# Two transformer layers with a mixture of experts: routing batch by batch into fixed expert regions, 16 expert tiles inside the batches, expert outputs added to the result by scatters, and query and key parts stored as six rows

## What was changed

Routing is done for each batch inside the scheduled order: each expert owns a fixed region of rows in DRAM, a running count gives each token its row, and four indirect DMAs for each token tile scatter its rows and, beside them, a small record with the token's number and weight. From the counts of the first three batches a table of 16 full tiles is made; these early tiles are jobs of the scheduler too. The other 55 tiles follow behind the batches. W1 is loaded for each tile from DRAM instead of being held in SBUF. The base of the result lies in DRAM, and each tile's output, already weighted, is added to it by an indirect DMA that accumulates, each waiting for the one before; one copy then moves the sum into the output. The parts of q and k are written as six rows side by side (three DMAs instead of one for each piece) and read back by one DMA instead of four. The scheduler counts ScalarE's changes of function kind and has other weights, and the buffers are laid out anew.

```diff
--- before.py
+++ after.py
...
+NE, HID = 8, 1024
+HC = HID // P
+NTT = B * TT
+TILES = 2 * NTT + NE - 1
+EARLY = 16
+REG = B * T + P
+DUMMY = NE * REG
+MW = 5
...
+    for t in range(TT):
+        jobs.append(job("pool", "send", b, t, cost=5.2, lag=2.5, after=[("route", b)]))
+    if b == B - 2:
+        jobs.append(job("dve", "early_tiles", cost=3.5, after=[("route", b)]))
+    if b == B - 1:
+        jobs.append(job("dve", "late_tiles", cost=5.0, after=[("route", b)]))
+        for e in range(NE):
+            jobs.append(job("pool", "pad", e, cost=1.1, lag=2.5, after=[("late_tiles",)]))
...
+def tile_jobs():
+
+    last = 2 * B * GROUPS - 1
+    jobs = []
+    for e in range(NE):
+        jobs.append(job("sp", "w2_in", e, cost=0.1, lag=6.0, after=[("w2_in", e - 1)] if e else
+                        [("vc", B - 1, 3), ("qk2", B - 1, 7), ("ln4", B - 1, 1), ("send", B - 2, TT - 1), ("base_out", B - 2)]))
+    jobs.append(job("sp", "consts_in", cost=0.2, lag=5.0, after=[("w2_in", NE - 1), ("score", last - 1, NSTEP - 1, HG - 1)]))
+
+    def get(j):
+        after = [("consts_in",), ("early_tiles",)] + [("xturn", j - 2)] * (j > 1) + [("put", j - 8)] * (j > 7)
+        jobs.append(job("sp", "x_get", j, cost=0.2, lag=2.4, after=after))
+
...
+    for j in range(EARLY):
+        if j + 2 < EARLY:
+            get(j + 2)
+            turn(j + 2)
+            weights(j + 2)
+        if j + 1 < EARLY:
+            up(j + 1)
+        down(j)
+        if j + 1 < EARLY:
+            gain(j + 1)
...
-        parts_d = nc.dram_tensor("parts_d", [2, 2, D, NPART, T], BF16).ap()
-        base_d = nc.dram_tensor("base_d", [B, T, D], F32).ap()
-        flat_d = nc.dram_tensor("flat_d", [B, T, D], F32).ap()
-        xs_d = nc.dram_tensor("xs_d", [SLOTS, D], F32).ap()
-        ys_d = nc.dram_tensor("ys_d", [SLOTS, D], F32).ap()
+        parts_d = nc.dram_tensor("parts_d", [2, 2, CHUNKS, D, ROWS6, BANK], BF16).ap()
+        acc_d = nc.dram_tensor("acc_d", [2 * B * T, D], F32).ap()
+        xs_d = nc.dram_tensor("xs_d", [DUMMY + P, D], F32).ap()
+        mt_d = nc.dram_tensor("mt_d", [DUMMY + P, MW], F32).ap()
...
-                sp.dma_start(parts_d[i % 2, k, m * P:(m + 1) * P, :, half * BANK:(half + 1) * BANK],
-                             split_in[i % 2][1][:, u % 4]).then_inc(s_pout[i % 2][u % 4], 16)
+                dst, parts = parts_d[i % 2, k, half, m * P:(m + 1) * P], split_in[i % 2][1][:, u % 4]
+                for at, first, n in ((0, 0, NPART), (NPART, 1 - k, 2), (NPART + 2, part_at(k, 0), 1)):
+                    sp.dma_start(dst[:, at:at + n], parts[:, first:first + n]).then_inc(s_pout[i % 2][u % 4], 16)
...
-                    cols = slice(half * BANK, (half + 1) * BANK)
                     for k, dst in ((0, qs[slot]), (1, ks[slot])):
-                        rows_of = parts_d[i % 2, k, g * w:(g + 1) * w]
-                        sp.dma_start(dst[0:NPART * HD, half],
-                                     rows_of[:, :, cols].rearrange("(g d) n t -> (d n) g t", d=HD))\
+                        sp.dma_start(dst[0:STACK, half],
+                                     parts_d[i % 2, k, half, g * w:(g + 1) * w].rearrange("(g d) n t -> (d n) g t", d=HD))\
                           .then_inc(s_stack[slot][half], 16)
-                        for r, pair in enumerate(PAIRS):
-                            sp.dma_start(dst[(NPART + r) * HD:(NPART + r + 1) * HD, half],
-                                         rows_of[:, part_at(k, pair[k]), cols].rearrange("(g d) t -> d g t", d=HD))\
-                              .then_inc(s_stack[slot][half], 16)
...
+            def w2_in(e):
+                if e == 0:
+                    filled(sp, "vc", B - 1, 3)
+                    filled(sp, "qk2", B - 1, 7)
+                    sp.wait_ge(s_t2, 2 * B)
+                    sp.wait_ge(s_bout, 16 * (B - 1))
+                    sp.wait_ge(s_sent[B - 2], 64 * TT)
+                sp.dma_start(W2s[:, e], A["W2"][e].rearrange("(c p) n -> p c n", p=P)).then_inc(s_w2in, 16)
...
+            def w1_load(e, k):
+                sp.dma_start(w1c[:, k], A["W1"][bass.ds(e, 1)].rearrange("o (c p) n -> p (o c) n", p=P)).then_inc(s_w1[k], 16)
+
+            def w1_in(j):
+                if j >= 2:
+                    filled(sp, "up", j - 2, 1)
+                w1_load(at(te_i, j, NE - 1), j % 2)
...
+            def tile_in(row, k, slot):
+                sp.dma_start(xg[:, k], xs_d[bass.ds(row, P)]).then_inc(s_xg[k], 16)
+                sp.dma_start(mt_in[:, slot], mt_d[bass.ds(row, P)]).then_inc(s_xg[k], 16)
...
+            def x_next(i, n):
+                row = at(row_i, i + EARLY, DUMMY)
+                if n >= 2:
+                    sp.wait_ge(s_tx, i - 1)
+                sp.wait_ge(s_put, i * 16 + 16 * (EARLY - 7))
+                tile_in(row, n % 2, n % 8)
+
+            def w1_next(i, n):
+                e = at(te_i, i + EARLY, NE - 1)
+                if n >= 2:
+                    sp.wait_ge(s_mid, i * 2 - 2)
+                w1_load(e, n % 2)
+
+            def sp_step(i, half, n):
+                if not isinstance(i, int) or i + 1 < LATE:
+                    x_next(i + 1, n + 1)
+                w1_next(i, n)
+
+            x_next(0, 0)
+            steps(sp, sp_step)
+            sp.wait_ge(s_put, 16 * TILES)
+            sp.dma_start(out.rearrange("b (q t) d -> (b q) (t d)", q=P // B),
+                         acc_d[0:B * T].rearrange("(p t) d -> p (t d)", p=P)).then_inc(s_fin, 16)
+            sp.wait_ge(s_fin, 16)
...
+            def send(b, t):
+                if t == 0:
+                    pool.wait_ge(s_route, b + 1)
+                    if b == 0:
+                        pool.wait_ge(s_fill, 16 * FILLS)
+                for n in range(2):
+                    to = bass.IndirectOffsetOnAxis(ap=slot_i[:, n, t:t + 1], axis=0)
+                    pool.indirect_dma_start(xs_d, to, h[b % 2][:, t], None).then_inc(s_sent[b], 16)
+                    pool.indirect_dma_start(mt_d, to, mt[:, t, n], None).then_inc(s_sent[b], 16)
+
+            def pad(e):
+                if e == 0:
+                    pool.wait_ge(s_tab, 2)
+                    pool.memset(zrow[:], 0.0)
+                    pool.drain()
+                pool.indirect_dma_start(xs_d, bass.IndirectOffsetOnAxis(ap=pad_i[:, e:e + 1], axis=0), zrow[:], None)\
+                    .then_inc(s_pad, 16)
+
+            def add_out(k, slot):
+                pool.indirect_dma_start(acc_d, bass.IndirectOffsetOnAxis(ap=mt_in[:, slot, MW - 1:MW].bitcast(I32), axis=0),
+                                        yo[:, k], None, compute_op=ALU.add).then_inc(s_put, 16)
+
+            def put(j):
+                pool.wait_ge(s_yo, j + 1)
+                if j:
+                    pool.wait_ge(s_put, 16 * j)
+                else:
+                    pool.wait_ge(s_bout, 16 * (B - 1))
...
+                add_out(j % 2, j % 8)
...
-            pool.wait_ge(s_route, 1)
-            pool.wait_ge(s_zeros, 16)
-            for c in range(B):
-                pool.wait_ge(s_fl[c], 16)
-                for t in range(TT):
-                    for n in range(2):
-                        tile = c * TT + t
-                        pool.indirect_dma_start(
-                            xs_d, bass.IndirectOffsetOnAxis(ap=slot_i[:, n, tile:tile + 1], axis=0),
-                            fl[c][:, t], None).then_inc(s_sent[c], 16)
-
-            for t in range(NTT):
-                k, r = t % CB_SLOTS, t // CB_SLOTS
-                if r:
-                    pool.wait_ge(s_cmb, t - CB_SLOTS + 1)
-                else:
-                    for q in range(2):
-                        pool.wait_ge(s_ys[q], 16 * ((TILES + 1 - q) // 2))
-                for n in range(2):
-                    pool.indirect_dma_start(
-                        cmb[:, n, k], None, ys_d,
-                        bass.IndirectOffsetOnAxis(ap=slot_i[:, n, t:t + 1], axis=0)).then_inc(s_got[k], 16)
+            def put_late(i, n):
+                pool.wait_ge(s_yo, i + (EARLY + 1))
+                pool.wait_ge(s_put, i * 16 + 16 * EARLY)
+                add_out(n % 2, n % 8)
+
+            for i in range(LATE):
+                put_late(i, i)
...
-                dve.tensor_copy(w1c[:, k].rearrange("p c n -> p (c n)"),
-                                W1s[:, bass.ds(e, 1)].rearrange("p o c n -> p (o c n)")).then_inc(s_w1c, 1)
...
-            for t in range(NTT):
-                k, r = t % CB_SLOTS, t // CB_SLOTS
-                e1, e2, rest = (cmb[:, n, k] for n in range(3))
-                dve.wait_ge(s_got[k], 32 * (r + 1))
-                dve.tensor_scalar(e1, e1, wt[:, 0, t:t + 1], None, ALU.mult)
-                dve.drain()
-                dve.scalar_tensor_tensor(out=e1, in0=e2, scalar=wt[:, 1, t:t + 1], in1=e1, op0=ALU.mult, op1=ALU.add)
-                dve.drain()
-                dve.tensor_tensor(e1, e1, gb4[:, t // TT], ALU.mult)
-                dve.drain()
```

(215 more changed lines are left out.)

643 lines of the change are left out of this document (318 added, 325 removed).

## What the kernel has to compute

```python
def _token_moe(h, gate_W, gate_b, exp_W1, exp_b1, exp_W2, exp_b2):
    ...
    logits = flat @ gate_W + gate_b
    top_v, top_i = jax.lax.top_k(logits, TOP_K)
    w = jax.nn.softmax(top_v, axis=-1)
    ...
    for e in range(NUM_EXPERTS):
        mid = jax.nn.gelu(flat @ exp_W1[e] + exp_b1[e], approximate=False)
        y_e = mid @ exp_W2[e] + exp_b2[e]
        out = out + w_full[:, e:e + 1] * y_e
    return out.reshape(B, T, D)
x = x + _attention(_layernorm(x, ln1_g, ln1_b), Wq, bq, Wk, bk, Wv, bv, Wp, bp)
x = x + _token_moe(_layernorm(x, ln2_g, ln2_b), gate_W, gate_b, exp_W1, exp_b1, exp_W2, exp_b2)
...
h = _layernorm(x, axis=-1) * (1 + ca) + sa
x = x + ga * _L0_attn_ref(h, L0_attn_wq, L0_attn_wk, L0_attn_wv)
h = _layernorm(x, axis=-1) * (1 + cb) + sb
x = x + gb * _L0_ffn_ref(h, L0_ffn_w_gate, L0_ffn_w_up, L0_ffn_w_down)
...
x = x + ga * _L1_attn_ref(h, L1_attn_W_attn, L1_attn_alpha, L1_attn_beta, L1_attn_gamma)
h = _layernorm(x, axis=-1) * (1 + cb) + sb
x = x + gb * _L1_ffn_ref(h, ...)
```

## Where the time went without the edit

| | |
|---|---|
| profiled execution | 3258.61 us, span 3256.9 us |
| TensorE busy (matmul / weight load) | 2559.5 us (79%) / 1557.3 us (48%) |
| VectorE, ScalarE, GpSimd busy | 1713.9 us (53%), 1259.9 us (39%), 675.3 us (21%) |
| mean granted TensorE clock | 0.89 |
| hardware DMA queue q1 | 196318 packets, 162.26 MB, 18.6% of 16 engines |
| software DMA queue q0 | 6144 packets, 16.79 MB, 1.6% |

### One profiled run, no edit

One profiled execution on the slowest core, in us unless ns is written; L12 is line 12 of the kernel. 1 busy time (PEld: TensorE's weight loads), 2 busy tenths in 40 slices (PEclk: granted clock), 3 DMA queues, 4 the chain that ended last, 5 costly groups with the idle time before them and its releaser, 6 DMA issues.

```text
span 3256.9 us, 46933 instructions
## 1 busy us (share of the span) xinstructions
PE 2559.5 (79%) x15311; PEld 1557.3 (48%) x15312; DVE 1713.9 (53%) x3088; ACT 1259.9 (39%) x2939; POOL 675.3 (21%) x821
## 2 busy tenths in 40 slices
PE   2365789888999989899996888998687159999980
PEld 1133444445444445444443444443343159999970
DVE  6015645768655578666566766665464112222226
ACT  0111234444555443355453345644444023333320
POOL 1002330224410134140112411131201520000016
PEclk8677989899999989899997999998798579999995
DMA  3600030002321211122100112210220821111116
GB/s 107 140 0 0 13 93 21 21 1 59 106 40 21 40 32 49 30 75 52 40 21 32 59 21 54 65 41 31 71 48 14 330 83 37 37 35 35 35 54 182
DMA packets 202649, 181.41 MB, mean 56 GB/s; under 512 B 63258, under 2 KB 193114, under 8 KB 202330
## 3 DMA queue, kind: packets, MB, share of 16 engines
q1 hardware_dynamic: 196318, 162.26, 18.6%
q0 software_dynamic: 6144, 16.79, 1.6%
HBM read 113.38 MB, written 64.81 MB: 55 GB/s over the span
## 4 chain that ended last, share of the span: by engine, by line
PE 46%; issue 23%; DVE 10%; POOLq 6%; POOL 5%; SPq 3%; DMA 3%; DVEq 2%; ACT 2%; ACTq 0%
PE ps L2113 8%; PE ps L2126 7%; PE ps L2021 6%; PE ps L2069 5%; PE ps L2051 4%; DVE mcol L1653 4%; PE ps L1921 3%; PE ps L1894 3%; PE ps L1937 2%; DMA ks<-parts_d 2%; POOL cmb L1197 2%; POOL xs_d L1185 2%; SPq L915 1%; PE ps L2024 1%; PE ps L1965 1%
## 5 line engine op out<-in xcount | busy, mean ns | idle before, releaser
L1340 ACT ACTIVATE er<-ps 128x512 f32<-128x512 f32 (+3 forms) x1536 | 657.1, 495 | 641.9 <-PE ps L2055 296.3
L1653 DVE TENSOR_REDUCE mcol<-ps 128x1 f32<-128x768 f32 (+6 forms) x704 | 694.0, 1026 | 339.9 <-PE ps L2024 331.3
L2021 PE MATMUL ps<-ks,qs 96*128 96x512 bf16 (+3 forms) x1536 | 416.6, 352 | 125.7 <-DMA ks<-parts_d 72.5
L2051 PE MATMUL ps<-qs,ks 99*128 99x512 bf16 (+3 forms) x1536 | 446.4, 345 | 30.9 <-ACT er L1340 18.1
L2069 PE MATMUL ps<-er,vg 128*32 128x512 f32 (+3 forms) x3072 | 323.0, 507 | 5.2 <-ACT er L1340 4.2
L2021 PEld LDWEIGHTS ps<-ks,qs 96*128 96x128 bf16 x1536 | 132.8, 104 | 307.0 <-DVE mcol L1653 140.0
L2051 PEld LDWEIGHTS ps<-qs,ks 99*128 99x128 bf16 x1536 | 149.7, 101 | 249.5 <-ACT er L1340 146.4
L2113 PE MATMUL ps<-xgT,w1c 128*128 128x128 f32 x2272 | 268.2, 277 | 1.1 <-DVE w1c L1787 1.1
L2113 PEld LDWEIGHTS ps<-xgT,w1c 128*128 128x128 f32 x2272 | 262.2, 194 | 1.5 <-issue 1.4
L2126 PE MATMUL ps<-W2s,midT 128*128 x1136 | 256.8, 379 | 0.0
L2024 PE MATMUL ps<-mask_q,identb 128*128 128x128 bf16 x1024 | 232.3, 239 | 0.0
(11 more groups left out here) (257 smaller groups left out, 3530.4 us busy)
## 6 DMA issues: line engine op xcount, KB each, us to landing
parts_d<-split_p SPq DMA_DIRECT2D x64, 384.0 KB, 2.9
qs<-parts_d SPq DMA_DIRECT2D x64, 192.0 KB, 3.2
qs<-parts_d SPq DMA_DIRECT2D x192, 64.0 KB, 3.0
ks<-parts_d SPq DMA_DIRECT2D x64, 192.0 KB, 3.5
ks<-parts_d SPq DMA_DIRECT2D x192, 64.0 KB, 3.3
xs_d<-zero SPq DMA_DIRECT2D x1, 9088.0 KB, 45.1
xg<-xs_d SPq DMA_DIRECT2D x71, 128.0 KB, 2.0
ys_d<-yo SPq DMA_DIRECT2D x71, 128.0 KB, 1.7
```

The costliest lines, as they stand in the source:

```text
L1340: act.activation(er[:, piece % ER, off:], ps[:, bank, off:], ACT.Exp, scale=SCALE1).then_inc(s_read["act"], 1)
L1653: dve.reduce_max(units, part, AX.X, negate=True).then_inc(s_read["dve"], 1)
L2021: mm = pe.matmul(part, qs[slot][0:STACK, half, hh, qt % 4 * P:(qt % 4 + 1) * P], ks[slot][0:STACK, lo // BANK, hh, 0:n], start=True, stop= ...
L2051: mm = pe.matmul(ps[:, bank, off:], ks[slot][0:STACK + NPART, kt // 4, hh, kt % 4 * P:(kt % 4 + 1) * P], qs[slot][0:STACK + NPART, qc, hh, ...
```

## Expected

TensorE was taken to bound the kernel except for about 121 us idle between 2500 and 3000 us and 97 us behind the last tile. Late tiles from 2625 to 3027 us, end at 3060, plus 10: 3070 us, range 3000 to 3150.

## Timing with the edit

The edit saved 6.9% of the run time.

The changed kernel takes 3038.95 us, the median of 4 runs (3034.54 to 3040.99), against 3261.93 us for the kernel before (4 runs). The ratio is 0.9309, interval 0.9288 to 0.9329. The profiled spans differ by 3256.9 - 3036.2 = 220.7 us.

A forecast was written before the change was run, and what follows sets the result against it.

The forecast's parts named there:

- The last stage: Behind the last tile: gather stage removed, one 4 MB DRAM-to-DRAM copy (20 to 25 us) after the last accumulating scatter: -97 + 28.
- The rival that was named: Accumulating scatters wait behind weight packets, 11 us each; 55 late tiles last 605 us, not 402; about 3275 us; slower side 0.05.
- The early tiles fill the idle stretch: Near the batches' end, 16 early tiles' 116 us of matmuls mostly fit into 121 us of TensorE holes, 42 us of scatters beside.
- +10 us inside the batches: In the batches: 96 more scatters on GpSimd and doubled parts in DRAM, less the fewer loads, put at +10 us.
- the start of the late tiles: Behind the batches: 55 late tiles start at about 2625 us and end at 3027 us, before the +10.

## Afterwards

### Why the forecast of the time held although three of its terms were off

The forecast was 3070 us (3000 to 3150), 192 us less than before; the kernel took 3038.95 us, 223 us less. The main cause is that expert work behind the batches is gone or moved, 160 us of the gain: no gather stage (75.6 us), 16 tiles moved forward (52.7 us net), three of four batches routed earlier (31.9 us). The other 59.5 us are batches that end earlier. The table takes this from landmarks of the traces (last store of the base, first tile behind the batches, last down product), with the kernel whose 71 tiles all run behind the batches, 3089.7 us, in between. The early tiles were tested by taking them out; the gather stage and the routing are read from the landmarks alone.

| part | us |
|---|---|
| the batches end earlier, early tiles left out: 2514.9 to 2455.4 | -59.5 |
| from there to the first tile: 128.0 to 96.1, with 40 scatters on GpSimd, 1.27 us apart, and not 64 | -31.9 |
| 16 tiles moved forward: -116.0 behind, +63.3 in front | -52.7 |
| behind the last product: 96.8 to 21.2, no gathers | -75.6 |
| sum (the spans differ by 220.7) | -219.7 |

- **The last stage was right.** The forecast took out 97 us for the gathers and put 28 us for the final copy and the scatter ahead of it (its sum ends at 3060 us, where its own 3027 + 28 give 3055). 21.2 us came: a last accumulating scatter, and one 4 MB copy that landed 14.6 us after its issue, where 20 to 25 us had been worked out from a fill with zeros.
- **The rival that was named did not come.** It had the accumulating scatters wait behind the weight packets, 11 us each, a price for which the forecast names no row. They landed in 3.8 us at the median while the DMA engines were 0.67 busy, and TensorE ran 350 us of late tiles without a gap, at 7.25 us a tile, as it had before.
- **"The early tiles fill the idle stretch" was the step that was mis-sized.** The forecast let 116 us of matmuls vanish into 121 us of holes. With all 16 taken out the kernel took 3089.7 us, so they are worth 50.8 us; with 8 it took 3064.84 us. Two costs were missed. The first eight tiles compete with the last batch, whose last store comes 34.8 us later; the traces put this on TensorE, busy for 95.0 of the 100 us from 2400 to 2500 with eight early tiles and for 52.9 us without. The second eight compete on GpSimd: their output scatters stand behind or among the last batch's 32 scatters (16 of rows, 16 of records) and the 8 that write zero rows into the experts' regions, and the barrier at the batches' end, where all engines wait for each other, comes behind the last of them. That the second eight cost 31 us is measured (the first late tile starts at 2614.8 and not at 2583.8 us); that this queue is the reason is read from the trace, and no run put the scatters elsewhere. In the chain of the changed kernel (start, us, what) the last ones pass one by one, 4.6 us apart, before the barrier opens:

```profile
2560.14 0.96 POOL mt_d L1282
...
2582.96 3.86 DMA acc_d<-yo,mt_in
2587.57 3.86 DMA acc_d<-yo,mt_in
2592.16 3.83 DMA acc_d<-yo,mt_in
2596.72 3.78 DMA acc_d<-yo,mt_in
2601.01 4.72 POOLq L892
...
2609.70 4.92 DMA w1c<-in_W
```

The same queue holds up TensorE. It stands still for 14.25 us, until VectorE has moved an output tile, and VectorE's moves waited 35.9 us in all for such scatters:

```profile
2572.07 3.76 PE L2309 MATMUL ps<-xgT,w1c 128*128 128x128 f32 x16 [14.25 <-DVE yo L1930]
```

- **"+10 us inside the batches" had the wrong sign, and hid that error.** The forecast saw only added work there: 96 more scatters, twice the parts in DRAM. The batches in fact end 59.5 us earlier when the early tiles don't press on them. Two changes that the forecast had passed over, and one (the six-row parts) that it had counted in this +10, were undone one by one. Fewer zeros ahead of the first input: with about the old amount back the kernel took 22.8 us longer, in full. The six-row parts: with three rows back, 15.4 us longer, as TensorE waits 29.5 us and not 16.2 us for key stacks. The scheduler's new weights: with the old ones, 42.5 us longer, as TensorE waits 95.1 us and not 26.2 us ahead of transposes. At the last store of the base the old parts cost 17.6 us and the old weights 30.5 us (the other 12 us of the weights come behind it), and the fill is worth 19.4 us there (the wait went from 60.7 to 41.3 us). Together that is 67.5 us, where 59.5 us are seen. The 8 us between may be the price of the added scatters, or the parts may not simply add, since they were undone with the early tiles in place; no run took the scatters of the first three batches away, so this stays open.
- **How it came out near.** The late tiles were forecast to start at 2635 us (2625 and the 10 for the batches) and started at 2615 us. Three terms were off. With the last store of the kernel before, 2515 us, and the +10 as the forecast's end of the batches (it names none itself), the batches without early tiles end 70 us sooner than forecast (2455 us), the way from there to the tiles is 14 us shorter (96 against 110 us), and the early tiles give back 63 us that the forecast did not have. These errors have opposite signs, and two of them are larger than the miss of 31 us. Together they put the start of the late tiles 20 us too late; most of the rest of the miss is the last stage, 33 us in the forecast (3027 to 3060) and 21 us measured. That the time came so near is in good part luck.
- The scheduler's new weights were changed together with the jobs. That the old ones cost 42.5 us shows what the weights are worth in this kernel, not what they would bring to the kernel before.

### What to carry to other kernels

Work moved into an idle stretch is seldom free: count what it needs on every engine's queue there, above all a serial chain that a barrier waits for, and test its worth by taking it out, half and whole. A transfer ahead of the first input was paid in full at the end here, so try to issue a fill that is needed late behind that input (no run here did). When an experiment also makes one wait stricter, look at the pace of the loop before reading its time: in the first kernel without early tiles the fetch of a tile waited for the scatter five tiles back, and it took 3110.57 us; with the wait for the one eight back, as in the changed kernel (and 13 in place of 5 tiles written out ahead of the loop), it took 3089.7 us, 21 us less.

### What the runs showed of the hardware that was not expected

- A fill of 4,096 KB with zeros in pieces of 256 B took 21.4 us to land, a DRAM-to-DRAM copy of the same size in rows of 32 KB took 14.6 us, though it reads DRAM too. In the run with 4,992 KB more zeros the packets under 512 B rose from 51,242 to 71,226, by 19,984, which is 4,992 KB in 256 B pieces within 16. The Trainium skill, "DMA: Bandwidth & Descriptors", Specifications, says that transfers want 512 B or more for line rate, since below that the engine reads, modifies and writes. The two rows agree with the direction; the mechanism itself no run here shows.
- An accumulating scatter of 128 rows of 1 KB keeps GpSimd for 1,539 ns and lands in 3.8 us; a plain scatter of the same rows takes 0.98 us and lands in 2.5 us. The Trainium skill, same page, section "Anatomy of one DMA — SWDGE (gpsimd) path", has a fit of 2.0 us plus the bytes over 436 GB/s, which is an estimate of 2.3 us for 128 KB: near the plain scatter's 2.5 us, and 1.5 us short of the accumulating one.
